# Accumulators of edge counts and messages opened and closed by products of data instead of products of zeros

### What does this kernel compute?

```python
xn = layernorm(x)
# gnn
msg_sum = segment_sum(xn[src], dst)          # 20000 edges -> 1250 rows
deg     = segment_sum(ones, dst)
h = xn @ W_self + (msg_sum / max(deg, 1)) @ W_neigh + b
h = where(h >= 0, h, 0.01 * h)
gnn = h / max(norm(h, axis=1), 1e-12)
# mix: linear attention, 8 heads, then @ w_proj + b_proj
x = x + gnn + mix(xn)
# ffn: ternary weights in groups of 128, width 1408
x = x + (silu(n @ wq_gate.T) * (n @ wq_up.T)) @ wq_down.T    # n = layernorm(x)
```

### What does the change do?

The products of zeros are gone, with their tile and its memset. The first pair of a window's head opens the accumulation (`start`), and the last pair of its head is moved behind the tail and closes it (`stop`). In `messages`, the low product of the last source tile is moved behind the branch and closes each half. The one-hot buffers of a head, which were given back to VectorE by a semaphore of their own (`head_free`) after the head, are given back with `a_done`, at the end of the window.

```diff
             pool.iota(iota[:, :], pattern=[[1, KEYS]], base=0, channel_multiplier=0,
                       allow_small_or_imprecise_dtypes=True).then_inc(gnn_const, 1)
-            pool.memset(zero16[:, :], 0.0).then_inc(gnn_const, 1)
...
                 if w >= HEADS:
-                    dve.wait_ge(head_free, w - HEADS + 1)
+                    dve.wait_ge(a_done, w - HEADS + 1)
...
-            def pair_counts(w, m):
+            def pair_counts(w, m, first=False, last=False):
                 for n in range(PAIR):
-                    last = pe.matmul(ps[:, A_BANK + w % 2, 0:KEYS], lo_hot[0:UK, m + n, :], key_hot[0:UK, m + n, :],
-                                     start=False, stop=False, skip_group_check=True)
-                return last
+                    ins = pe.matmul(ps[:, A_BANK + w % 2, 0:KEYS], lo_hot[0:UK, m + n, :], key_hot[0:UK, m + n, :],
+                                    start=first and n == 0, stop=last and n == PAIR - 1, skip_group_check=True)
+                return ins
+
+            def head_counts(w, u):
+                pe.wait_ge(head_ready, PAIRS * w + u + 1)
+                return pair_counts(w, w % HEADS * RCH + PAIR * u, u == 0, u == PAIRS - 1)
 
             def count_head(w):
-                bank = A_BANK + w % 2
...
-                pe.matmul(ps[:, bank, 0:2], zero16[:, :], zero16[:, 0:2], start=True, stop=False, skip_group_check=True)
-                for u in range(PAIRS):
-                    pe.wait_ge(head_ready, PAIRS * w + u + 1)
-                    last = pair_counts(w, w % HEADS * RCH + PAIR * u)
-                last.then_inc(head_free, 1)
+                for u in range(PAIRS - 1):
+                    head_counts(w, u)
...
             def count_window(w):
...
                 turn[0] = end
-                pe.matmul(ps[:, bank, 0:2], zero16[:, :], zero16[:, 0:2], start=False, stop=True,
-                          skip_group_check=True).then_inc(a_done, 1)
+                head_counts(w, PAIRS - 1).then_inc(a_done, 1)
...
                     for s in range(s0, s1):
-                        for qr in (0, 1):
-                            add(s, 0, qr, half, start=(s == 0 and qr == 0))
+                        add(s, 0, 0, half, start=(s == 0))
+                        if s < NT - 1:
+                            add(s, 0, 1, half)
                     if s1 == NT:
                         with pe.If(counts_have_low(rounds[d], LONG_MASK)):
                             for s in range(NT):
                                 add(s, 1, 0, half)
-                        pe.matmul(ps[:, M_BANK + half, 0:2], zero16[:, :], zero16[:, 0:2], start=False, stop=True,
-                                  skip_group_check=True).then_inc(msg_done if half else deg_done, 1)
+                        add(NT - 1, 0, 1, half, stop=True).then_inc(msg_done if half else deg_done, 1)
```

More of the change, by code:

```diff
@@ L108, in gnn_mix_ffn_kernel @@
         iota = at("iota", [P, KEYS], F16, WB + 14336)
-        zero16 = at("zero16", [P, P], F16, WB + 14976)
         junk = at("junk", [P, D], F16, WB + 15232)
@@ L209, in gnn_mix_ffn_kernel @@
         b_in = sem("b_in")
-        head_ready, head_free = sem("head_ready"), sem("head_free")
+        head_ready = sem("head_ready")
         tail_ready, tail_free = sem("tail_ready"), sem("tail_free")
@@ L1100, in head_rows_of @@
                 if w == 0:
-                    dve.wait_ge(gnn_const, 2)
+                    dve.wait_ge(gnn_const, 1)
                 if w >= HEADS:
-                    dve.wait_ge(head_free, w - HEADS + 1)
+                    dve.wait_ge(a_done, w - HEADS + 1)
                 first = dve.snap(first_chunk(w))
@@ L1424, in _ @@
             turn = [0]
-            def pair_counts(w, m):
+            def pair_counts(w, m, first=False, last=False):
                 for n in range(PAIR):
-                    last = pe.matmul(ps[:, A_BANK + w % 2, 0:KEYS], lo_hot[0:UK, m + n, :], key_hot[0:UK, m + n, :],
-                                     start=False, stop=False, skip_group_check=True)
-                return last
+                    ins = pe.matmul(ps[:, A_BANK + w % 2, 0:KEYS], lo_hot[0:UK, m + n, :], key_hot[0:UK, m + n, :],
[4 more added lines that the diff above has]
+                return pair_counts(w, w % HEADS * RCH + PAIR * u, u == 0, u == PAIRS - 1)
             def count_head(w):
-                bank = A_BANK + w % 2
                 if w == 0:
-                    pe.wait_ge(gnn_const, 2)
+                    pe.wait_ge(gnn_const, 1)
                     pe.wait_ge(y_ready, NT)
@@ L1547, in messages, with add @@
             def messages(d, part):
-                def add(s, ql, qr, half, start=False):
+                def add(s, ql, qr, half, start=False, stop=False):
                     first = HALF * half + 2 if qr == 0 and half else HALF * half
@@ L1552, in add @@
                     return pe.matmul(ps[0:ROWS[d], M_BANK + half, at_:at_ + wide], cnt[ql][d % CNT_PAIRS][0:ROWS[s], s, 0:ROWS[d]],
-                                     pn[qr][0:ROWS[s], s, first:first + wide], start=start, stop=False, skip_group_check=True)
+                                     pn[qr][0:ROWS[s], s, first:first + wide], start=start, stop=stop, skip_group_check=True)
                 if part == 0:
```

### What did one profiled run look like?

How to read it: one execution, slowest core, us unless ns; L and a number is a source line. 1 busy time by engine, 2 the same in 40 slices (tenths; PEclk the granted TensorE clock), 3 DMA queues, 4 the chain that set the end, 5 groups by cost and what they waited for, 6 DMA issues and landing times.

```text
span 486.4 us, 9576 instructions
## 1 busy us (share of the span) xinstructions
PE 458.8 (94%) x2748; PEld 389.7 (80%) x2748; DVE 398.0 (82%) x967; ACT 326.3 (67%) x783; POOL 179.1 (37%) x173
## 2 busy tenths in 40 slices
PE   3999999999899799999999999989999999999993
PEld 2788788789776477778887888878999999999983
DVE  5858645476888788896887888789999999999986
ACT  5286465613357868877888885368877887778761
POOL 3319300800400000000000000006899999999993
PEclk9999999999999999999999999999999999999997
DMA  8976332200023422332222211211011111100005
GB/s 309 355 252 216 94 104 64 86 1 2 7 89 100 132 58 79 96 98 67 67 67 73 89 51 34 77 34 55 2 32 34 32 34 33 34 11 3 0 10 203
DMA packets 34026, 38.75 MB, mean 80 GB/s; under 512 B 2350, under 2 KB 23246, under 8 KB 33968
## 3 DMA queue, kind: packets, MB, share of 16 engines
q1 hardware_dynamic: 33696, 37.69, 24.7%
q10 hardware_dynamic: 272, 0.36, 0.2%
HBM read 31.16 MB, written 6.89 MB: 78 GB/s over the span
## 4 chain that ended last, share of the span: by engine, by line
PE 70%; DVE 15%; issue 5%; ACT 5%; DVEq 2%; DMA 1%; SPq 1%
PE ps L1332 25%; PE ps L1624 20%; PE ps L1640 10%; PE ps L1428 5%; PE ps L1552 4%; DVE key_hot L1088 2%; DMA x_sb<-in_x 1%; PE ps L1348 1%; DVE lo_hot L1084 1%; PE ps L1322 1%; PE ps L1484 1%; DVE stats L899 1%; PE ps L1419 1%; DVE xn L912 1%; DVE x_sb L1216 1%
## 5 line engine op out<-in xcount | busy, mean ns | idle before, releaser
L568 POOL TENSOR_TENSOR up_s<-gate_s,up_s 128x512 f32<-128x512 f32 (+2 forms) x33 | 36.1, 1095 | 198.9 <-DVE up_s L1260 198.9
L1624 PE MATMUL ps<-xnT_h,t_w 128*128 128x384 f32 (+2 forms) x264 | 94.1, 357 | 1.2 <-DVE gate_s L1260 0.9
L1624 PE MATMUL ps<-xnT_l,t_w 128*128 128x384 f32 (+2 forms) x264 | 92.8, 352 | 0.0
L577 POOL TENSOR_TENSOR accT<-down_s,accT 128x512 f32<-128x512 f32 (+2 forms) x62 | 68.1, 1100 | 9.9 <-ACT down_s L819 8.8
L1084 DVE TENSOR_TENSOR lo_hot<-iota,edge 125x256 f16<-125x256 f16 x122 | 51.3, 421 | 22.8 <-PE ps L1428 14.0
L1332 PE MATMUL ps<-w_h,xnT_h 128*128 128x512 f32 (+1 forms) x160 | 66.3, 414 | 2.8 <-ACT ps L755 2.2
L1260 DVE SCALAR_TENSOR_TENSOR gate_s<-ps,sc,gate_s 128x512 f32<-128x512 f32 (+2 forms) x99 | 63.7, 644 | 1.1 <-ACT gate_s L819 0.5
L1332 PE MATMUL ps<-w_l,xnT_h 128*128 128x512 f32 (+1 forms) x160 | 63.7, 398 | 0.0
L1260 DVE SCALAR_TENSOR_TENSOR up_s<-ps,sc,up_s 128x512 f32<-128x512 f32 (+2 forms) x99 | 63.6, 642 | 0.0
L1332 PE MATMUL ps<-w_h,xnT_l 128*128 128x512 f32 (+1 forms) x160 | 63.3, 396 | 0.0
L1088 DVE TENSOR_SCALAR key_hot<-iota,edge 125x320 f16<-125x320 f16 x244 | 62.2, 297 | 0.1
(11 more groups left out here) (165 smaller groups left out, 1022.0 us busy)
## 6 DMA issues: line engine op xcount, KB each, us to landing
piece<-in_L_ffn_w_gate SPq DMA_DIRECT2D x11, 256.0 KB, 3.9
piece<-in_L_ffn_w_up SPq DMA_DIRECT2D x11, 256.0 KB, 3.7
piece<-in_L_ffn_w_down SPq DMA_DIRECT2D x11, 256.0 KB, 3.8
raw_f<-in_L_ffn_w_gate SPq DMA_DIRECT2D x11, 256.0 KB, 2.8
raw_f<-in_L_ffn_w_up SPq DMA_DIRECT2D x11, 256.0 KB, 2.9
ternary_gate_up<-t_out SPq DMA_DIRECT2D x22, 128.0 KB, 2.9
raw_f<-in_L_ffn_w_down SPq DMA_DIRECT2D x11, 256.0 KB, 3.1
tb_w<-ternary_gate_up SPq DMA_DIRECT2D x11, 256.0 KB, 2.8
```

The source lines that it names most:

```text
L568: pool.tensor_tensor(up_s[:, full_of(t) % 3, 0:w], gate_s[:, full_of(t) % 2, 0:w], up_s[:, full_of(t) % 3, 0:w], ALU.mult).then_inc(hid_re ...
L577: pool.tensor_tensor(acc_rows(t, slot), down_s[:, (add_turn(t, slot) - 1) % 3, 0:c1 - c0], acc_rows(t, slot), ALU.add).then_inc(added, 1)
L1624: last = pe.matmul(group_rows(t, slot), t_w[:, j % 3, part, n, :], xnT[q][:, n, c0:c1], start=(q == 0), stop=(q == 1))
```

### How long did it take before?

| what | value |
|---|---|
| measured time, median of 3 | 488.1 us |
| the profiled execution's own time | 488.25 us |
| its span in the trace | 486.4 us |
| TensorE busy | 458.8 us (94%) |
| VectorE busy | 398.0 us (82%) |
| ScalarE busy | 326.3 us (67%) |
| products of zeros that open a window (L1440) | 40, mean 166 ns |
| products of zeros that close a window (L1468) | 40, mean 168 ns |
| products of zeros that close a half of the messages (L1573) | 20, mean 178 ns |
| products that count edges (L1428) | 244, mean 298 ns |
| products of messages with `pn` high, low (L1552) | 200 and 200, mean 293 and 281 ns |

### Faster or slower?

New time over old: 0.9955, so close to no change.

The kernel after takes 485.75 us, the median of 6 runs (485.25 to 486.72), against 487.94 us for the kernel before (487.63 to 488.46): 2.2 us less, a ratio of 0.9955 with a 95% interval of 0.9942 to 0.9968. The profiled execution after took 486.72 us, with a span of 484.9 us; it is the slowest of the six.

The account below looks back on a forecast made before the run. The prediction took TensorE to nearly bound the kernel from about 150 to 320 us. Its terms of 0.9, 0.6 and 0.4 us summed to a gain of 1.9 us, giving 486.2 us, with a range of 484.9 to 487.8.

Parts of the forecast that it names:

- beside W_neigh and in the first step of the loop: W_neigh stretch and start of the tile loop: some 30 products of zeros, back to back, give about 0.9 us.
- the middle of the loop: Middle of the tile loop: some 40 products, 1.2 us, doubtful because TensorE already waits for ScalarE; a third counted, 0.4 us.
- The price of one product: On TensorE: each product of zeros holds it 0.03 us, the distance to the next start; about 3.0 us for all 100.
- Windows 0 to 2: First windows: TensorE waits for VectorE's one-hot rows, so the six products removed there are worth nothing.
- The last three steps of the loop: Last part of the tile loop: some 20 products, with TensorE again back to back, give about 0.6 us.
- The feed-forward stage: Stage after the tile loop: follows TensorE and should start and end earlier by the same amount.
- The feared loss: Pair behind the branch starts with an empty pipeline: 40 times 0.18 us, 7.2 us, ending at 492.3 us; chance of slower 0.08.
- The later release of the head buffers: Delays VectorE only in the first windows, where its idle time absorbs it.

### Why the prediction came true, though two of its terms were wrong

The main cause of the gain: 100 products of zeros left TensorE's queue, and where TensorE bounds the kernel they had held it. Beside the products with W_neigh a pair of them, opener and closer, cost 0.13 us, 0.065 us each: a step there took 4.24 us with them and 4.11 without. With all of them put back into the changed kernel, in its new order, it took 488.33 us, the time of before (ratio 1.0001), and a step took 4.24 us again.

**The direction and the size came out, the size in part by luck.** 486.2 us were predicted, a gain of 1.9 us on 488.1, with a range of 484.9 to 487.8; 485.75 us were measured, a gain of 2.2 us on 487.94. The mechanism was right: a shorter program for TensorE helps where TensorE is the bound. But two terms of the sum were wrong, in opposite directions: 0.98 us too little beside W_neigh and in the first step of the loop, 0.4 us too much in the middle of the loop.

**The price of one product was mis-sized.** The prediction took 0.03 us for each, the distance from its start to the next product's start. That distance is no measure of what a product holds where f32 weights follow: without a closer, the first W_neigh product is likewise recorded 0.03 us after the start of the product ahead, which is then a count of 320 columns that takes 0.135 us. The 0.03 holds for the opener, which f16 weights follow: the start of the first count moved 0.03 us closer to the products ahead of it (0.26 to 0.23 us from the start of the transposes). It does not hold for the closer of a window, where the f32 weights of W_neigh follow. Their load could begin only when the closer started, at 173.91 us in the step looked at, and two columns were too short to cover it; the delay shows one product later, in 0.48 us from the last count to the second W_neigh product instead of 0.37. So a closer cost about 0.11 us, and opener and closer together 0.13 to 0.14, which is the 4.24 less 4.11. A closer of 256 columns showed it: the step stayed 4.24 us long, so the columns rode free under the load. On the W_neigh stretch and the first step of the loop 30 products gave 1.88 us (1.42 and 0.46), against the 0.9 forecast; with all products put back, 1.16 of the 1.42 came back.

The Trainium skill, in "TensorE: Matmul & The Clock Gate", section "Step-by-step: what each phase is for", says that TensorE pulls the next load of weights ahead while the running product streams; the two traces agree, with the load at the start of the closer (173.91) before and at the start of the last count (174.92) after. The same page's section "LDWEIGHTS (loading the stationary operand)" gives the time of a load as the number of stationary columns over 1.2, in ns: an estimate of 0.107 us for 128 columns; it names no data type. The loads themselves are recorded here at 0.10 us for f16 weights, which agrees, and at 0.19 us for f32 weights, which does not. The prices that were paid, 0.11 us for the closer ahead of f32 weights and 0.03 us for the opener ahead of f16 weights, match neither record; the measurements decide.

**The middle of the loop gave nothing, not a third.** A third of 1.2 us was counted there, for some 40 products, on the thought that TensorE's wait might absorb the rest. It absorbed all: six steps took 66.69 us before and 66.72 after, although 48 products were gone, and the wait for ScalarE's bias rows rose from 2.2 to 3.6 us. With products put back there alone (46 in the six steps, two just ahead) the six steps took 66.67 us and the wait was 1.8 us; the whole kernel then took 486.13 us, with the changed kernel's ratio to the kernel before (0.9957 and 0.9955). What bounds these steps is a chain through VectorE: with 0.71 us of its work (a bn_stats, which collects the statistics of the layer norm) left out in seven steps, the six steps took 63.56 us, the chain of waits went over to TensorE, and the kernel took 481.29 us. ScalarE is the one TensorE is seen to wait for, but it hands on VectorE's delay: at one such wait it had itself waited 0.26 us for VectorE's statistics just before it wrote the bias rows. At 0.065 us each, an estimate, the 48 products would have given another 3.1 us.

**The other terms.** Windows 0 to 2 were counted as nothing and gave 0.10 us; TensorE's wait for VectorE's one-hot rows is 3.7 us in both traces. The last three steps of the loop were counted with 0.6 us for some 20 products and gave 0.68 (0.24 and 0.44) for 16. The feed-forward stage was expected to keep its length and did: from its first product to its last it took 161.62 us before and 161.60 after. The stretch behind that last product was 0.3 us shorter in the profiled execution after, but it lies between 4.5 and 5.5 us in the six traces, with and without products of zeros.

**The feared loss did not come.** The strongest way to a slower kernel was that the pair behind the branch would start with an empty pipeline in every window, at 0.18 us for each. That price set a pair's duration (0.45 us) against a distance between starts (0.27 us); behind that same pair the next product started after 0.29 us (162.62 to 162.91), so the price was counted too high. In the traces of the windows with a tail beside W_neigh the eight products stand without a gap, and with the new order and the old products of zeros together the kernel was as fast as before. The later release of the head buffers cost nothing either.

From the mix stage to the feed-forward stage, where the products had stood, the traces give 2.63 us, more than the 2.2 us between the medians; the span of the profiled execution after is only 1.5 us shorter, because it came to the mix stage 1.45 us late. The interval of the ratio, 1.6 to 2.8 us, is the safer statement for the whole kernel, and holds both.

### What carries over to other kernels?

Price a short product on TensorE by what must be loaded for the product behind it, and not by its own columns: read the length of a step with and without it, or the distance from the product ahead of it to the second product behind it. Open and close accumulations with products that are needed anyway, of enough columns to cover the next load. And before the savings of an engine are summed over a kernel, ask stretch by stretch whether that engine is the bound: TensorE was busy 55.48 of 57 us and waited 2.2 us, and yet a chain through another engine set the pace of six steps.

### What did the runs show of the hardware that was not expected?

A closing product of 2 columns and one of 256 columns cost TensorE the same: a step of 4.24 us with either, 4.11 us without closers and openers. The record's start of a product did not show the cost: the first W_neigh product, with f32 weights, is recorded 0.03 us after the start of the product ahead of it, be that a closer of 2 columns, one of 256, or a count of 320. The cost is seen only from the last count to the second W_neigh product: 0.48 us with a closer of either width, 0.37 us without. The load of 128 columns of weights is recorded at 0.10 us for f16 and at 0.19 us for f32.
